# An adaLN transformer block on one core: the beginning in another order, with the large loads moved behind the first rows of Q and K

### What does this kernel compute?

```python
# x: (4, 512, 256); 16 heads of 16; F = 704; 8 experts with LoRA of rank 16, the best 2 are used
mod = (silu(c) @ wmod).reshape(4, 6, 1, 256)
sa, ca, ga, sb, cb, gb = (mod[:, n] for n in range(6))       # |ga|, |gb| at least 0.25
h = layernorm(x) * (1 + ca) + sa                             # "LN1"
q, k, v = split(h @ in_proj.T + bias)
scores = q @ k.T * SCALE + (pos_k - pos_q) * alibi_slopes    # causal mask
att = maximum(softmax(scores), 1e-10) @ v
x = x + ga * (att @ out_w.T + out_b)
h = layernorm(x) * (1 + cb) + sb
logits = h @ gate_w.T                                        # top 2, softmax of the two
for each chosen expert e of a token, with its weight:
    h1 = h @ w1.T + (h @ A1[e].T) @ B1[e].T * 2
    h3 = h @ w3.T + (h @ A3[e].T) @ B3[e].T * 2
    a  = silu(h1) * h3
    ffn += weight * (a @ w2.T + (a @ A2[e].T) @ B2[e].T * 2)
x = x + gb * ffn
```

### What does the change do?

LN1 is computed in five groups of blocks instead of three. On VectorE the slope rows wait, in the plan, for their load, and the first LN1 is planned ahead of them. GpSimd sets its zeros first, then issues the loads of the position rows; the 15 copies of slope rows go from SyncE's to GpSimd's queue. The first step's rows of K are read back from ScalarE's queue. The load of the rest of `wmod` and that of `wo` go behind the landing of the first rows of Q on GpSimd's queue; the loads of `a13` and `b13` behind it on SyncE's; those of `w13`, `w2`, `a2`, `b2` and the rest of x behind the second step's regroup. The matmul `u` waits for `a13` alone. Some costs, aimed times and arrivals in the timetable are other ones, the first `p1` is aimed at 28 us instead of 32, and `base` is planned up to three ahead of `g1` instead of two; all five orders are planned anew from that.

```diff
+    LN1_BLOCKS = ((0, 2), (2, 2), (4, 4), (8, 4), (12, 4))
...
-        FIRST, PACE_A, FIRST_F, PACE_F = 32.0, (9.0, 25.0), 72.0, 9.6
+        FIRST, PACE_A, FIRST_F, PACE_F, AHEAD = 28.0, (9.0, 25.0), 72.0, 9.6, 28.0
...
-        step("dve", "slopes", cost=3.2, aim=12)
-        step("sp", "slope_rows", cost=1.0, aim=14, after=[("slopes",)], lag=4.0)
-        for n in range(3):
-            step("sp", "load", n, cost=(0.6, 1.6, 2.5)[n], aim=(26, 30, 36)[n], after=[("in", "x2")])
+        step("dve", "slopes", cost=3.2, aim=12, after=[("in", "slope")])
+        step("pool", "slope_rows", cost=8.0, aim=14, after=[("slopes",)], lag=3.0)
+
+        step("pool", "load", 0, cost=1.0, aim=FIRST, after=[("regroup", 0, 0)], lag=4.0)
+        step("sp", "load", 1, cost=1.5, aim=FIRST, after=[("regroup", 0, 1)], lag=6.0)
+        step("pool", "load", 2, cost=4.5, aim=FIRST + 1, after=[("load", 0)], lag=4.0)
+        step("sp", "load", 3, cost=4.0, aim=FIRST + 12, after=[("regroup", 1, 1)], lag=10.0)
+        step("sp", "load", 4, cost=0.6, aim=FIRST + 20, after=[("load", 3)], lag=7.0)
...
+                if s == 0:
+                    step("act", "regroup_k", n, cost=1.5, aim=ahead + n, after=[("write", s, n)], lag=3.0)
...
-                step("pe", "base", n, cost=1.72 if full else 0.86, aim=aim, after=[("h2", s), n > 1 and ("g1", n - 2)], take=True)
+                step("pe", "base", n, cost=1.72 if full else 0.86, aim=aim, after=[("h2", s), n or ("load", 3), n > 2 and ("g1", n - 3)], take=True)
...
             for kind, *key in order["sp"]:
-                if kind == "slope_rows":
...
-                    if n == 0:
-                        load(xs[:, NB:, :], xv[:, NB:, :], "x_rest_in")
-                    elif n == 1:
+                if kind == "load":
+                    n, = key
+                    if n == 1:
+                        sp.wait_ge(sem["rows_landed_0"], rows_landed(0))
+                        load(a13[:], a13T.rearrange("(k p) n -> p k n", p=P), "u_in")
                         load(b13[:], b13T, "ffn_in")
-                        load(a13[:], a13T.rearrange("(k p) n -> p k n", p=P), "ffn_in")
+                    elif n == 3:
+                        sp.wait_ge(sem["zero_done"], 5)
                         load(w13[:], w13T.rearrange("(k p) n -> p k n", p=P), "ffn_in")
...
                         load(b2[:], b2T, "ffn_in")
+                    else:
+                        load(xs[:, NB:, :], xv[:, NB:, :], "x_rest_in")
...
-                    for row, many in K_RUNS:
-                        sp.dma_start(KA[row * DH:(row + many) * DH, keys_of(s // 2, s % 2), heads, :],
-                                     scratch[KT + n, s % 2, 0:many].rearrange("c (d h) q -> (c d) h q", d=DH)).then_inc(sem[f"rows_landed_{n}"], 16)
+                    if s > 0:
+                        rows_of_keys(sp, s, n, "rows_landed")
...
             load(wmod_s[:, :, 0:2 * D], wmod_v[:, :, 0:2 * D], "wmod_in")
+            nc.gpsimd.memset(V[:], 0.0).then_inc(sem["zero_done"], 1)
...
+            nc.gpsimd.memset(half_c[:], 0.5).then_inc(sem["zero_done"], 1)
             for i in range(3):
                 load(QA[R_POS + i:R_POS + i + 1, :, :, :], pos_q, "pos_in")
...
+                elif kind == "load":
+                    n, = key
+                    if n == 0:
+                        pool.wait_ge(sem["rows_landed_0"], rows_landed(0))
+                        load(wmod_s[:, :, 2 * D:], wmod_v[:, :, 2 * D:], "wmod_rest_in")
...
+                elif kind == "regroup_k":
+                    n, = key
+                    act.wait_ge(sem[f"parts_out_{n}"], 32)
+                    rows_of_keys(act, 0, n, "first_keys_landed")
...
                     if s == 0:
-                        pe.wait_ge(sem["ffn_in"], 128)
+                        pe.wait_ge(sem["u_in"], 16)
```

More of the change, by code:

```diff
@@ L25, with __init__ @@
 class Timetable:
-    def __init__(self, banks):
+    def __init__(self, banks, shift):
+        self.shift = shift
         self.steps, self.kinds = {}, {e: {} for e in ENGINES}
@@ L38, in step @@
         lag = {"pe": 0.25, "act": 0.1, "dve": 0.1, "pool": 0.12, "sp": 2.0}[engine] if lag is None else lag
-        self.steps[name] = (engine, cost, aim, [a for a in after if isinstance(a, tuple)], take, gives, lag)
+        self.steps[name] = (engine, cost, aim + self.shift.get(kind, 0), [a for a in after if isinstance(a, tuple)], take, gives, lag)
         self.kinds[engine].setdefault(kind, []).append(name)
@@ L118, in adaln_block @@
     K_RUNS = ((0, 3), (3, 2), (5, 1))
-    ROWS_LANDED = 16 * 9
+    Q_DMAS = sum(many for _, many, _ in Q_RUNS)
     def p1_units(u, g):
@@ L157, in nth_pv, with rows_landed @@
         return NG * s + g + 1
+    def rows_landed(s):
+        return 16 * (Q_DMAS * (s + 1) + len(K_RUNS) * s)
     def octet(s, k):
@@ L166, in timetable @@
     def timetable():
-        FIRST, PACE_A, FIRST_F, PACE_F = 32.0, (9.0, 25.0), 72.0, 9.6
-        t = Timetable(8)
+        FIRST, PACE_A, FIRST_F, PACE_F, AHEAD = 28.0, (9.0, 25.0), 72.0, 9.6, 28.0
+        SHIFT = dict()
+        t = Timetable(8, SHIFT)
         step = t.step
-        t.arrivals = {("in", n): at for n, at in dict(x=5.0, x2=12.0, x_rest=24.0, wqkv=10.0, wmod=9.0, wmod_rest=22.0, rows=18.0,
-                                                      wo=24.0, ffn=48.0).items()}
+        t.arrivals = {("in", n): at for n, at in dict(x=4.5, slope=9.5, x2=8.5, wqkv=11.5, wmod=7.0, rows=20.0).items()}
         start = [FIRST]
@@ L179, in timetable @@
         step("dve", "modt", 0, cost=0.4, aim=1, after=[("mod", 0)], gives=("mod", 0))
[L180 to L183, removed]
-        step("dve", "slopes", cost=3.2, aim=12)
-        step("sp", "slope_rows", cost=1.0, aim=14, after=[("slopes",)], lag=4.0)
-        for n in range(3):
-            step("sp", "load", n, cost=(0.6, 1.6, 2.5)[n], aim=(26, 30, 36)[n], after=[("in", "x2")])
+        step("pe", "mod", 1, cost=3.6, aim=FIRST + 4, after=[("load", 0)], take=True)
+        step("dve", "modt", 1, cost=0.4, aim=FIRST + 5, after=[("mod", 1)], gives=("mod", 1))
+        step("pe", "grow", cost=1.8, aim=FIRST + 4, after=[("load", 0)], take=True)
+        step("dve", "grows", cost=2.4, aim=FIRST + 5, after=[("grow",)], gives=("grow",))
+        step("dve", "slopes", cost=3.2, aim=12, after=[("in", "slope")])
[5 more added lines that the diff above has]
+        step("sp", "load", 4, cost=0.6, aim=FIRST + 20, after=[("load", 3)], lag=7.0)
         for b in range(B):
@@ L190, in timetable @@
             step("act", "gates", b, cost=0.5, aim=FIRST + 9 + b, after=[("gwide", b)], gives=("gwide", b))
[L191 to L194, removed]
+        for n, (first, many) in enumerate(LN1_BLOCKS):
+            aim = (0, 14)[n] if n < 2 else start[4 * (n - 1)] - 38
+            step("dve", "stat", n, cost=0.4 * many + 0.7, aim=aim, after=[("in", ("x", "x2")[n]) if n < 2 else ("load", 4)])
             step("act", "seed1", n, cost=0.15, aim=aim, after=[("stat", n)])
-            step("dve", "rstd1", n, cost=1.8, aim=aim, after=[("seed1", n)])
+            step("dve", "rstd1", n, cost=1.7, aim=aim, after=[("seed1", n)])
         for s in range(NST):
             b, u = s // 2, s % 2
-            ahead = start[2 * s] - (28 if s else 30)
+            ahead = start[2 * s] - AHEAD
             if s == 1:
                 ahead = start[0] - 12
-            step("dve", "xhat1", s, cost=0.65, aim=ahead, after=[("rstd1", min(s, 2)), s and ("h1T", s - 1)])
+            step("dve", "xhat1", s, cost=0.65, aim=ahead, after=[("rstd1", s if s < 2 else b + 1), s and ("h1T", s - 1)])
             step("pe", "h1T", s, cost=0.9, aim=ahead, after=[("xhat1", s)], take=True)
@@ L212, in timetable @@
                 step("sp", "write", s, n, cost=1.1, aim=ahead + n, after=[("split", s, n), s > 1 and ("regroup", s - 2, n)], lag=5.0)
-                step("sp", "regroup", s, n, cost=3.3, aim=ahead + n, after=[("write", s, n), s > 1 and ("p2", s - 2, N2[u] * (n + 1) // 2 - 1)], lag=4.0)
+                if s == 0:
+                    step("act", "regroup_k", n, cost=1.5, aim=ahead + n, after=[("write", s, n)], lag=3.0)
+                step("sp", "regroup", s, n, cost=3.2 if s == 0 else 4.2, aim=ahead + n, after=[("write", s, n), s > 1 and ("p2", s - 2, N2[u] * (n + 1) // 2 - 1)], lag=4.0)
         for b in range(B):
@@ L229, in timetable @@
                     i += k * half1
-                    step("pe", "p1", s, i, cost=0.22 if u else 0.25, aim=aim, after=[("regroup", s, k), s or ("slope_rows",), s or ("in", "rows")], take=True)
-                    cost = 0.615 if u else (0.7 if i % 3 < 2 else 1.0)
+                    step("pe", "p1", s, i, cost=0.23 if u and i % 2 == 0 or not u and i % 3 < 2 else 0.18 if u else 0.24, aim=aim, after=[("regroup", s, k), s or ("slope_rows",), s or ("in", "rows"), s or ("regroup_k", k)], take=True)
+                    cost = (0.615, 0.48)[i % 2] if u else (0.7 if i % 3 < 2 else 1.0)
```

(54 more changed lines are left out.)

9 lines of the change are left out of this document (removed).

### Where does the old version spend its time?

The page is one execution under the profiler, slowest core; times in us unless marked ns, Lnnn a source line. Parts: engine busy times, 40 slices in busy tenths (PEclk is TensorE's granted clock), DMA queues, the critical chain, the costliest instruction groups (busy, mean ns, idle before and its releaser), DMA issues.

```text
span 622.3 us, 11358 instructions
## 1 busy us (share of the span) xinstructions
PE 541.1 (87%) x3888; PEld 409.3 (66%) x3888; DVE 410.2 (66%) x1296; ACT 308.6 (50%) x930; POOL 228.3 (37%) x465
## 2 busy tenths in 40 slices
PE   2466797999889989899998998999899999999995
PEld 2342365776657766666776665777576878788773
DVE  3758878664598787749876784867967455354433
ACT  1204996356475457657747765675655121212110
POOL 7201550144343441525334053344224153443442
PEclk9995599899899989899999997999999999999998
DMA  9397205111200052120005211100000000000000
GB/s 230 100 327 192 64 3 131 48 52 27 52 2 19 2 149 64 45 53 19 3 26 128 73 31 32 40 2 3 1 18 3 0 1 18 0 18 1 18 0 18
DMA packets 29770, 31.32 MB, mean 50 GB/s; under 512 B 6033, under 2 KB 25361, under 8 KB 29713
## 3 DMA queue, kind: packets, MB, share of 16 engines
q1 hardware_dynamic: 28752, 28.56, 16.7%
q0 software_dynamic: 960, 2.03, 1.1%
HBM read 21.87 MB, written 8.39 MB: 49 GB/s over the span
## 4 chain that ended last, share of the span: by engine, by line
PE 50%; DVE 19%; ACT 14%; issue 5%; SPq 4%; POOL 4%; DMA 3%; POOLq 0%; DVEq 0%; ACTq 0%
PE ps L1133 10%; PE ps L1146 8%; ACT ps L657 7%; PE ps L1166 6%; PE ps L1062 5%; DVE ps L842 4%; ACT prob L679 4%; SPq L440 4%; PE ps L1158 3%; PE ps L1159 2%; DVE act L919 2%; PE ps L1106 2%; DVE sil L915 2%; PE ps L1041 2%; DVE prob L850 1%
## 5 line engine op out<-in xcount | busy, mean ns | idle before, releaser
L657 ACT ACTIVATE ps<-ps,shift 128x256 f32<-128x256 f32 (+3 forms) x256 | 129.5, 522 | 49.3 <-DVE shift L842 48.7
L842 DVE CUSTOM_DVE_ANT_0 ps<-ps,masks 128x256 f32<-128x256 f32 (+3 forms) x256 | 118.8, 517 | 33.9 <-PE ps L1022 17.0
L679 ACT ACTIVATE prob<-ps 128x512 f32<-128x512 f32 x160 | 86.5, 626 | 32.6 <-PE ps L1041 32.5
L915 DVE SCALAR_TENSOR_TENSOR sil<-sil,ps 128x256 f32<-128x256 f32 (+1 forms) x96 | 40.2, 418 | 73.7 <-ACT sil L728 41.0
L1133 PE MATMUL ps<-h2T,w 128*128 128x256 f32 x352 | 86.3, 388 | 1.7 <-DVE qk_r L813 1.5
L1146 PE MATMUL ps<-um,b 128*128 128x256 f32 x320 | 84.0, 390 | 1.9 <-DVE act L919 1.4
L608 POOL TENSOR_TENSOR gsum<-act,pickWT 128x256 f32<-128x256 f32 (+1 forms) x48 | 37.7, 785 | 101.1 <-DVE act L919 101.0
L1133 PEld LDWEIGHTS ps<-h2T,w 128*128 128x128 f32 x352 | 66.7, 195 | 11.8 <-DVE qk_r L813 2.0
L1020 PE MATMUL ps<-KA,QA 102*128 102x256 bf16 (+1 forms) x256 | 52.3, 283 | 21.1 <-DMA KA<-qk_scratch 11.8
L601 POOL TENSOR_TENSOR gw<-act,pickWT 128x256 f32<-128x256 f32 (+1 forms) x48 | 35.5, 739 | 90.8 <-DVE act L919 88.5
L1041 PE MATMUL ps<-QA,KA 105*128 105x256 bf16 (+1 forms) x384 | 66.2, 263 | 3.0 <-ACT ps L657 1.2
(11 more groups left out here) (150 smaller groups left out, 935.4 us busy)
## 6 DMA issues: line engine op xcount, KB each, us to landing
qk_scratch<-qk_p SPq DMA_DIRECT2D x32, 192.0 KB, 2.5
QA<-qk_scratch SPq DMA_DIRECT2D x96, 64.0 KB, 2.3
KA<-qk_scratch SPq DMA_DIRECT2D x16, 192.0 KB, 3.0
KA<-qk_scratch SPq DMA_DIRECT2D x16, 128.0 KB, 2.9
result<-xs SPq DMA_DIRECT2D x8, 256.0 KB, 2.2
xs<-in_x SPq DMA_DIRECT2D x1, 1536.0 KB, 7.0
w<-in_w13T SPq DMA_DIRECT2D x1, 1408.0 KB, 11.8
prob<-in_wmod POOLq DMA_DIRECT2D x1, 1024.0 KB, 5.7
```

What stands on the lines that cost most here:

```text
L657: last = activation(scores, scores, ACT.Exp, scale=-1.0, bias=shift[:, s % 2, h, blk % 2:blk % 2 + 1], accum_out=zsum[:, s % 2, h, blk % 2 ...
L679: activation(prob_of(s, g)[:, at * 512:(at + 1) * 512], bank_of("p2", s, i), ACT.Exp).then_inc(sem["p2_exp"], 1)
L842: last = nc.vector.tensor_tensor_reduce(out=scores, in0=scores, in1=qmask[:, S - wide:S], scale=-1.0, scalar=3.3e38, op0=ALU.add, op1=ALU. ...
L915: linked(stt(out=sil[m0:m0 + m, slot, :], in0=sil[0:m, slot, :], scalar=1.0, in1=hidden[0:m, 0:HS], op0=ALU.add, op1=ALU.mult))
```

### How fast was the old version?

| what | before |
|---|---|
| median of 3 runs, us | 623.9 (619.49 to 625.24) |
| the profiled execution: its own time / its span, us | 624.16 / 622.3 |
| TensorE (PE) busy, us (share of the span) | 541.1 (87%) |
| VectorE (DVE) busy | 410.2 (66%) |
| ScalarE (ACT) busy | 308.6 (50%) |
| GpSimd (POOL) busy | 228.3 (37%) |
| mean granted TensorE clock | 0.95 |
| chain of waits: PE / DVE / ACT / SyncE's queue / DMA | 50% / 19% / 14% / 4% / 3% |

### What did the forecast say?

The prediction took a chain of small steps and SyncE's queue to bound the beginning, TensorE the rest. First scores 22 to 23 us earlier, less 5 to 6 us, left 17: 607 us, 597 to 617 in 8 of 10.

### Did it help?

The kernel now needs 2.9% less time.

The changed kernel takes 605.1 us (603.95 to 606.29) against 624.3 us for the kernel before, run beside it; the ratio is 0.971, with a 95% interval of 0.965 to 0.976. So 19.2 us went, 3%, and the forecast of 607 us was 2 us off. The reasons behind that forecast hold much less well, as the experiments show.

The account below looks back on a forecast made before the run.

Parts of the forecast that it names:

- 22 to 23 us won at the beginning: At the kernel's start: LN1 first, the write alone and K on its own queue bring first scores 22 to 23 us earlier.
- First scores near 30 us: At the start of attention: LN1 at about 6 us, split at 19.5, write some 4, rows perhaps 5.5; before, 52.79 us.
- TensorE is the bound behind, so most of it reaches the end.: After the beginning: TensorE, busy 91.29 of 100 us between 200 and 300 us, passes most of the 22 to 23 us on.
- What is given back, 5 to 6 us: Loss from w13, w2 and a2 loads ahead of the first log-sum rows, later rest of wmod, new plan: 5 to 6 us.
- The way to a slower kernel: Late weights and log-sum rows stall p2 and first feed-forward step, TensorE idles further on: about 632 us; slower 0.05.

### Why was the prediction right, and where its reasons were not?

**The number.** Forecast was 607 us, in 597 to 617, as 22 to 23 us won at the beginning less 5 to 6 us given back. Measured were 605.1 us and a gain of 19.2 us. The sum came out right by luck, because two errors cancelled: the beginning was worth much less than its term, and the new plan, booked as a loss, was worth most.

**The main cause.** Most of the gain comes from three edits of the timetable that reach all eight steps, called the steady order here: `base` (the feed-forward's first matmul) planned three ahead of `g1` instead of two, the new planned costs of attention, and attention aimed 4 us earlier. Put alone on the old beginning, they took 15.5 us off (ratio 0.976). The new beginning (loads, queues, LN1) put alone on the old steady order took 6.5 us off (ratio 0.990). Together these would be 22.0 us, so roughly 70% of the gain is the steady order and 30% the beginning. Within the steady order, `base` three ahead takes off 0.6% to 1.0% in each of four settings, and the new costs together with the earlier aims 1.5% as a pair, though the aims alone cost 0.5%; why that pair helps is not shown. In TensorE's time the steady order gave 6.5 us less idle and 7.9 us less busy, with 13.7 us less of that at the lower clock level (1.2 GHz, granted 0.5).

**First scores near 30 us.** The prediction added LN1's start at 6 us, 13.5 us to the first split, 4 for the write and 5.5 for the rows, which makes 29.0, and said 30. They came at 34.84 us, 18.0 us earlier and not 22 to 23. That LN1 behind the slope rows and writes behind large loads set the old start was right: LN1 began at 3.64 us instead of 17.73, and the write went out as soon as its data was split, landing in 3.08 us instead of 6.78. Two terms were too small. From the start of LN1 to the split it took 18.9 us, not 13.5: `mod` had left TensorE by 11.2 us, but VectorE took its result only at 14.60 us, behind the slope rows that now follow LN1 (11.6 to 14.2 us), and the matmuls of Q and K started at 16.02 us. And the rows took 8.7 us from the landing of the write, not 5.5: with K on ScalarE's queue the rows of Q that ended it still took 6.25 us, the rows of both halves being in flight together and the DMA engines busy nearly all the time from 26 to 36 us. The Trainium skill, "DMA: Bandwidth & Descriptors", section "Issuing engines are not separate DMA queues", says that transfers started by different engines share the same 16 DMA engines and interleave, so that a second queue saves only the time to issue. The trace agrees: the K rows took 4.7 to 5.6 us (medians by size) to land from ScalarE's queue in this stretch, and about 3.0 us from SyncE's over the whole kernel before.

**"TensorE is the bound behind, so most of it reaches the end."** This is the step that failed. With the new beginning alone the first scores came 18.7 us earlier, the first `p2` 13.6, the first `base` 10.0 and the last matmul 5.4; the median fell by 6.5 us. In the changed kernel 18.0 us at the first scores were 10.8 at the first `p2`. Two things stand in the way. One is the load of the rest of `wmod`, moved behind the rows of Q: it landed at 43.8 us, and in TensorE's fixed order the transpose of log-sums that were ready at 50.4 us stood behind spreads of the gates until 57.9 us. With that one load put back early, `p2` started 8.8 us sooner and the kernel took 594.6 us, 1.9% less than the change. The plan (by the kernel's own planner) had that load landing at 37.9 us and the gates' last matmul done at 50.4 us, with the transpose at 48.7 us between them; on the chip it came 6 us later and its matmuls ran at the lower level: 16 matmuls of `mod` took 3.57 us at a granted 0.5 and 1.84 us at 1.0 once the load was early. The other is that level itself. With the new beginning alone TensorE's idle time falls by 10.6 us, but its busy time rises by 5.2, with 10.1 us more of it at the lower level. The stretch around the first scores is not what adds this: the kernel before has it too, 22.8 us of busy time from 44.7 to 78.9 us, beside 22.9 us in two stretches from 32.7 to 63.4 us. It is a further stretch, from 87.3 to 100.9 us with 11.9 us of busy time, behind a wait of 2.6 us for rows of the log-sums. No run took the clock apart from the order, so what this level costs by itself is not shown.

**What is given back, 5 to 6 us.** The prediction put it on the loads of w13, w2 and a2 ahead of the first rows of the log-sums, on the rest of wmod, and on the new plan. The first was wrong: SyncE issued the first rows of the log-sums at 58.53 us and w13 at 60.46, behind them. The second was real and alone twice the size of the whole term: with that load early the kernel took about 11 us less. Added to the 6.5 us of the new beginning alone that would be about 17 us, the forecast's own size, but no run put the two together on the old steady order. The third had the wrong sign. The prediction named the new plan only as a loss; TensorE's remaining waits after 100 us in the kernel before (about 40 us idle, and 26 us busy at the lower level) were the room for a gain, and no term asked what it was worth.

**The way to a slower kernel**, late weights stalling `p2` and the feed-forward to about 632 us, did not come about: the first `base` came 8.9 us earlier than before. `p2` was stalled by a late load, but by the rest of `wmod`, at a price of about 11 us inside a gain.

### What carries over to other kernels?

When a diff moves the start of a statically ordered kernel and also edits the costs that its planner uses, these are two changes: look for the idle and slow-clock time in the steady part before booking the plan as noise, and try each alone. An earlier start is worth only what passes the next wait, so follow it link by link, and above all ask of every load that is pushed back which step in a fixed order waits for it and what stands behind that step. Here one 1 MB load moved behind the urgent rows cost about 11 us, although no urgent step read it.

### What did the runs show of the hardware?

- Small VectorE operations were stretched beside GpSimd's setting of zeros. Before, five of the six writes of slope rows took 0.27 to 0.30 us each; the first took 4.92 us, from 11.21 to 16.13, while GpSimd set zeros from 11.99 to 15.99 us (what held it before 11.99 is not shown). With the zeros set earlier, from 2.22 to 6.24 us, all six took 0.27 to 0.28 us, and instead one 0.17 us operation of LN1 took 1.51 us at 4.71 us. Not all were: the 0.25 us operation at 4.43 us took its usual time. The Trainium skill, "SBUF — State Buffer", section "Terms", says that VectorE and GpSimd share a pair of ports under an exclusive lock, and that the loser blocks fully; the stretched operations fit that, but no run took the zeros away.
- The granted clock reads 1.00 in the profile's windows before its first record (19.1 us in the changed kernel), but the matmuls there run at the lower level: the 16 of `mod` took 3.58 us at 7.62 us, and as many took 1.84 us at 28.02 us when the rest of wmod was early.
- A queue can stand still in the act of issuing: two of SyncE's issues took 2.56 and 4.71 us in the kernel before, where most took about 0.5 us, and all later work of that queue waited.
